# Routing of a batch moved one projection chunk later, first expert weights prepared during the last chunk

## The diff under test

For every batch but the last, two chunks instead of one now stand ahead of the row matmul (L952), chunk 2 ahead of the slot matmuls (L960), and chunk 3 is cut in two: rows 0 and 1 ahead of the gathering matmuls (L968), rows 2 and 3 behind them. The first chunk of o of the next batch is loaded and split one step of the loop earlier, which takes one more case (more == "next") out of the loop. For the last batch two expert tiles instead of one stand ahead of the row matmul, and the low part of an expert tile is made earlier in VectorE's order, the first gelu ahead of the square root in ScalarE's. The first two tiles of W1 and W2 lie now where o_raw0 and o_hi0/o_lo0 lay, so that they are loaded once the low part of chunk 2 is made, and split once chunk 2 is used; before, both waited for the last chunk. The biases are at a place of their own.

```diff
--- before.py
+++ after.py
@@ -742,9 +742,14 @@
         self.G = 4
         self.K = H // self.G
         self.wo_hi, self.wo_lo = r("wo_hi", [P, H, D], F32R), r("wo_lo", [P, H, D], F32R)
-        self.o_raw = [r(f"o_raw{s}", [P, self.G, N]) for s in range(2)]
+        self.raw_at, self.split_at = [0, 0], [0, 0]
+        self.o_raw = [None, None]
+        for s in range(2):
+            self.raw_at[s] = r.at
+            self.o_raw[s] = r(f"o_raw{s}", [P, self.G, N])
         self.o_hi, self.o_lo = [None, None], [None, None]
         for s in range(2):
+            self.split_at[s] = r.at
             self.o_hi[s], self.o_lo[s] = r(f"o_hi{s}", [P, self.G, N], F32R), r(f"o_lo{s}", [P, self.G, N], F32R)
         self.end = r.at
         self.o_v = o_dram.rearrange("(h b) p n -> p h b n", b=B)
@@ -824,16 +829,24 @@
     NS = 4 + 4 + 1 + 5 + T + 1 + 1 + T + 1 + 3 + 1
 
     def batches(eng, body):
-        with eng.Fori(0, B - 1) as b:
+        with eng.Fori(0, B - 2) as b:
             body(b, True)
+        body(B - 2, "next")
         body(B - 1, False)
 
     def wait_used(eng):
         eng.wait_ge(chunk_used, B * K + 2)
 
+    def wait_raw_free(eng):
+        eng.wait_ge(lo_split, B * K - 1)
+
+    def wait_split_free(eng):
+        eng.wait_ge(chunk_used, B * K + 1)
+
     ex_sync, ex_gpsimd, ex_scalar, ex_tensor, ex_vector = experts(
-        nc, at, banks, zsel_hi, zsel_lo, place, weight, base_dram, (wait_used, zsel_lo_done, place_done, base_stored),
-        w1, b1, w2, b2, out)
+        nc, at, chunks, r, banks, zsel_hi, zsel_lo, place, weight, base_dram,
+        (wait_used, wait_raw_free, wait_split_free, zsel_lo_done, place_done, base_stored), w1, b1, w2, b2, out)
+    assert r.at <= nc.sbuf_usable_end, r.at
 
     with nc.Block() as block:
         @block.sync
@@ -850,12 +863,14 @@
 
             def body(b, more):
                 if more:
-                    for k in range(K):
+                    for k in range(1, K):
                         load_o(b + 1, k)
                         if k == 1:
                             load_x(b + 1)
+                    if more != "next":
+                        load_o(b + 2, 0)
                 else:
-                    for f in range(EARLY):
+                    for f in range(EARLY + 2):
                         first(f)
                 sp.wait_ge(base_ready, b * T + T)
                 sp.dma_start(base_dram[bass.ds(b, 1)].rearrange("o p t d -> p (o t) d"), x1[:]).then_inc(base_stored, 16)
@@ -869,6 +884,7 @@
             sp.wait_ge(wo_lo_split, K)
             load_x(0)
             first, rest = ex_sync(sp)
+            load_o(1, 0)
             batches(sp, body)
             rest()
 
@@ -881,17 +897,20 @@
 
             def body(b, more):
                 if more:
-                    high(b + 1, 0)
                     high(b + 1, 1)
                 else:
-                    first(-1)
+                    first(0)
                 act.wait_ge(step, b * NS + 9)
                 nc.scalar.activation(sd[:], ve[:], ACT.Sqrt).then_inc(sd_ready, 1)
                 if more:
                     high(b + 1, 2)
                     high(b + 1, 3)
+                    if more == "next":
+                        first(-1)
+                    else:
+                        high(b + 2, 0)
                 else:
-                    for f in range(EARLY):
+                    for f in range(1, EARLY):
                         first(f)
                 act.wait_ge(zsel_ready, b + 1)
                 nc.scalar.activation(zsel_hi[:, :, bass.ds(b * P, P)], banks[6][:, :].rearrange("p (c s) -> p c s", c=C),
@@ -902,6 +921,7 @@
             for k in range(1, K):
                 chunks.high_first(act, k)
             first, rest = ex_scalar(act)
+            high(1, 0)
             batches(act, body)
             rest()
 
@@ -924,11 +944,12 @@
 
         @block.tensor
         def _(pe):
-            def chunk(b, k, first=False):
-                pe.wait_ge(lo_split, b * K + k + 1)
+            def chunk(b, k, first=False, rows=range(T)):
+                if rows[0] == 0:
+                    pe.wait_ge(lo_split, b * K + k + 1)
                 if first:
                     pe.wait_ge(wo_lo_split, k + 1)
-                for t in range(T):
+                for t in rows:
                     if k == 0 and not first:
                         pe.wait_ge(x1_ready, b * T + (t - 2))
                     n = 0
@@ -939,29 +960,32 @@
                             n += 1
                     if k == K - 1 and t < T - 1:
                         last.then_inc(acc_ready, 1)
-                last.then_inc(chunk_used, 1)
+                if rows[-1] == T - 1:
+                    last.then_inc(chunk_used, 1)
 
             def body(b, more):
                 if more:
                     chunk(b + 1, 0)
+                    chunk(b + 1, 1)
                 else:
                     pe.wait_ge(x1_ready, B * T + 1)
                     first(0)
+                    first(1)
 
                 pe.wait_ge(diag_ready, b * T + T)
                 nc.tensor.matmul(banks[4 if more else 6][:, :], ones, diag[:], start=True, stop=True).then_inc(row_ready, 1)
                 if more:
-                    chunk(b + 1, 1)
+                    chunk(b + 1, 2)
                 else:
-                    first(1)
+                    first(2)
 
                 pe.wait_ge(sel_ready, b + 1)
                 nc.tensor.matmul(banks[5 if more else 6][:, 0:T], before, sel[:], start=True, stop=False)
                 nc.tensor.matmul(banks[5 if more else 6][:, 0:T], ones, selcum[:], start=False, stop=True).then_inc(slot_ready, 1)
                 if more:
-                    chunk(b + 1, 2)
+                    chunk(b + 1, 3, rows=range(0, T // 2))
                 else:
-                    first(2)
+                    first(3)
                 pe.wait_ge(onehot_ready, b * T + T)
                 for c in range(C):
                     for t in range(T):
@@ -972,9 +996,7 @@
                     last = nc.tensor.transpose(banks[7][:, t * P:(t + 1) * P], onehot[:, t, :], m("ident"))
                 last.then_inc(place_ready, 1)
                 if more:
-                    chunk(b + 1, 3)
-                else:
-                    first(3)
+                    chunk(b + 1, 3, rows=range(T // 2, T))
 
             for k in range(K):
                 chunk(0, k, first=True)
@@ -1014,6 +1036,8 @@
                     did(v.bn_aggr(mv[:, t], stats[:, t]))
                 after()
                 did(v.tensor_scalar(ve[:], mv[:, :, 1], EPS, None, ALU.add))
+                if not more:
+                    first(0)
                 dve.wait_ge(sd_ready, b + 1)
                 did(v.reciprocal(y[:], sd[:]))
                 after()
@@ -1034,15 +1060,13 @@
                     did(v.tensor_tensor_reduce(out=junk[:], in0=z2[:, t], in1=wr_all[:], scale=1.0, scalar=0.0,
                                                op0=ALU.mult, op1=ALU.add, accum_out=wraw[:, t:t + 1]))
                 after()
-                if not more:
-                    first(0)
                 did(v.tensor_scalar(wcol[:], wraw[:], br_all[:, 0:1], None, ALU.add))
                 did(v.tensor_scalar(weight[:, bass.ds(b, 1), :], wraw[:].rearrange("p (o t) -> p o t", o=1), br_all[:, 0:1], None, ALU.add))
                 after()
                 for t in range(T):
                     v.tensor_scalar(diag[:, t * P:(t + 1) * P], m("ident"), wcol[:, t:t + 1], None, ALU.mult).then_inc(diag_ready, 1)
                 if not more:
-                    first(1)
+                    first(2)
                 dve.wait_ge(row_ready, b + 1)
                 for t in range(T):
                     after()
@@ -1085,30 +1107,28 @@
             rest()
 
 
-def experts(nc, at, banks, zsel_hi, zsel_lo, place, weight, base_dram, routed, w1, b1, w2, b2, out):
-
-
-
-
-
-
-
-    wait_used, zsel_lo_done, place_done, base_stored = routed
+def experts(nc, at, chunks, tail, banks, zsel_hi, zsel_lo, place, weight, base_dram, routed, w1, b1, w2, b2, out):
+
+
+
+    wait_used, wait_raw_free, wait_split_free, zsel_lo_done, place_done, base_stored = routed
     r = Region(nc, at)
+    raw, split, apart = Region(nc, chunks.raw_at[0]), Region(nc, chunks.split_at[0]), Region(nc, chunks.raw_at[1])
     GB = 4
     NG = B // GB
-    w1_raw, w2_raw = ([r(f"{n}{s}", [P, 512]) for s in range(2)] for n in ("w1_raw", "w2_raw"))
-    w1_hi, w1_lo, w2_hi, w2_lo = ([r(f"{n}{s}", [P, 512], F32R) for s in range(2)] for n in ("w1_hi", "w1_lo", "w2_hi", "w2_lo"))
-    b1_sb = r("b1_sb", [P, FT])
-    b2_all = r("b2_all", [P, D])
+    w1_raw, w2_raw = ([raw(f"{n}{s}", [P, 512]) for s in range(2)] for n in ("w1_raw", "w2_raw"))
+    w1_hi, w1_lo, w2_hi, w2_lo = ([split(f"{n}{s}", [P, 512], F32R) for s in range(2)] for n in ("w1_hi", "w1_lo", "w2_hi", "w2_lo"))
+    assert raw.at <= chunks.raw_at[1] and split.at <= chunks.split_at[1]
+    b1_sb = tail("b1_sb", [P, FT])
```

(17 more changed lines are left out.)

## The program it belongs to

```python
x = x + attention(layernorm(x)) @ ... @ Wo        # x: (8, 512, 512); o: 16 heads of 128
x = x + ffn(layernorm(x), W_r, b_r, W1, b1, W2, b2)

def ffn(x, ...):
    K = 128
    weights = einsum('bsd,do->bso', x, W_r).squeeze(-1) + b_r
    topk_vals, topk_idx = top_k(weights, K)
    threshold = topk_vals[:, -1]
    sel_mask = weights > threshold[:, None]
    xg = take_along_axis(x, topk_idx[..., None], axis=1)
    h = gelu(einsum('bkd,df->bkf', xg, W1) + b1)       # W1: 512 x 2048
    blk = einsum('bkf,fd->bkd', h, W2) + b2            # W2: 2048 x 512
    gate = topk_vals > threshold[:, None]
    vals = blk * (take_along_axis(weights, topk_idx, axis=1) * gate)[..., None]
    return zeros_like(x).at[bidx, topk_idx].add(vals) + x * (~sel_mask)[..., None]
```

## The kernel as it stood

| | before |
|---|---|
| median of three runs | 2683.9 us (2683.03 to 2686.14) |
| profiled execution | 2683.84 us, its span 2682.0 us |
| PE busy | 2502.1 us, 93% |
| DVE / ACT / POOL busy | 1824.0 / 1415.5 / 1596.4 us |
| projection matmuls L937 | from 1996.3 to 2452.9 us of the span |
| chain that ended last, L937 | 9% |

### One profiled run, no edit

The page is one execution under the profiler, slowest core; times in us unless marked ns, Lnnn a source line. Parts: engine busy times, 40 slices in busy tenths (PEclk is TensorE's granted clock), DMA queues, the critical chain, the costliest instruction groups (busy, mean ns, idle before and its releaser), DMA issues. The chain is left out here.

```text
span 2682.0 us, 48953 instructions
## 1 busy us (share of the span) xinstructions
PE 2502.1 (93%) x12944; PEld 2070.0 (77%) x12944; DVE 1824.0 (68%) x6021; ACT 1415.5 (53%) x3938; POOL 1596.4 (60%) x1177
## 2 busy tenths in 40 slices
PE   4799999999999999999999999999968888878998
PEld 3688888888888888888888888888856777766876
DVE  6487787777877778778787787877854444554124
ACT  6466656666666666666665666656542122221442
POOL 0377777776777767677677777767733323332442
PEclk9899999999999999999999999999989999999999
DMA  3112222121221212212122222222234332321356
GB/s 115 54 52 71 63 55 66 51 70 52 65 67 51 70 51 66 67 51 70 53 64 59 62 67 55 63 59 63 55 109 166 105 106 94 132 103 51 110 165 211
DMA packets 145627, 211.71 MB, mean 79 GB/s; under 512 B 14912, under 2 KB 56128, under 8 KB 144576
## 3 DMA queue, kind: packets, MB, share of 16 engines
q1 hardware_dynamic: 145600, 211.37, 26.7%
HBM read 93.87 MB, written 50.33 MB: 54 GB/s over the span
## 5 line engine op out<-in xcount | busy, mean ns | idle before, releaser
L463 PE MATMUL bank<-xt_hi,w_hi 128*128 (+1 forms) x1536 | 612.8, 399 | 4.5 <-DVE causal_h L728 3.7
L463 PE MATMUL bank<-xt_lo,w_hi 128*128 (+1 forms) x1536 | 601.1, 391 | 0.0
L463 PE MATMUL bank<-xt_hi,w_lo 128*128 (+1 forms) x1536 | 600.4, 391 | 0.0
L436 POOL TENSOR_TENSOR qk_lo<-s_full,qk_hi 128x512 fp32r<-128x512 f32 x256 | 330.5, 1293 | 258.8 <-ACT qk_hi L556 258.5
L424 POOL TENSOR_TENSOR cosed<-s_full,rope 128x512 f32<-128x512 f32 x256 | 329.1, 1289 | 177.6 <-ACT s_full L545 177.5
L432 POOL TENSOR_TENSOR s_full<-cosed,s_swap 128x512 f32<-128x512 f32 x256 | 329.4, 1287 | 36.7
L463 PEld LDWEIGHTS bank<-xt_hi,w_lo 128*128 128x128 f32 x1536 | 289.1, 188 | 63.2
L780 POOL TENSOR_TENSOR o_lo<-o_raw,o_hi 128x2048 fp32r<-128x2048 f32 x32 | 146.6, 4582 | 318.9 <-ACT o_hi L880 270.6
L463 PEld LDWEIGHTS bank<-xt_hi,w_hi 128*128 128x128 f32 x1536 | 289.4, 188 | 58.0 <-DVE causal_h L728 4.0
L571 ACT ACTIVATE bank<-bank,shift 128x512 f32<-128x512 f32 (+3 forms) x512 | 261.9, 511 | 134.0 <-DVE bank L631 134.0
L429 POOL TENSOR_TENSOR s_swap<-s_swap,rope 128x512 f32<-128x512 f32 x256 | 330.2, 1290 | 0.6 <-DMA s_swap<-s_full 0.5
(11 more groups left out here) (170 smaller groups left out, 5831.3 us busy)
## 6 DMA issues: line engine op xcount, KB each, us to landing
s_swap<-s_full SPq DMA_DIRECT2D x512, 128.0 KB, 2.3
o_scratch<-o_sb SPq DMA_DIRECT2D x128, 256.0 KB, 2.0
o_raw<-o_scratch SPq DMA_DIRECT2D x32, 1024.0 KB, 6.2
xin<-in_L_attn_x SPq DMA_DIRECT2D x16, 1024.0 KB, 5.4
w_raw<-in_L_ffn_W SPq DMA_DIRECT2D x64, 256.0 KB, 3.6
base_scratch<-x SPq DMA_DIRECT2D x8, 1024.0 KB, 4.6
base<-base_scratch SPq DMA_DIRECT2D x32, 256.0 KB, 4.3
out<-base SPq DMA_DIRECT2D x32, 256.0 KB, 2.4
```

The source lines that it names most:

```text
L436: nc.gpsimd.tensor_tensor(qk_lo[k][:], s_full[k][:], f32(qk_hi[k][:]), ALU.subtract).then_inc(lo_done[k], 1)
L463: last = nc.tensor.matmul(banks[QB[k]][:, :], w[k][:, c, :], v[:, bass.ds(b, 1), c, :], start=(n == 0), stop=(n == 3 * C - 1))
```

## Forecast, written ahead of the run

The prediction took TensorE to set the time in the output projection. It summed 64 us for the projection, less 5 at the one-hots, plus 6 in the last batch: 65 us, so 2619 us, range 2608 to 2638.

## Measured

| | before | after |
|---|---|---|
| median of four runs | 2683.49 us (2683.03 to 2686.14) | 2614.75 us (2612.03 to 2615.07) |
| profiled execution, its span | 2683.84, 2682.0 us | 2615.07, 2613.2 us |

What follows compares the result with a forecast made beforehand.

Steps and rivals of the forecast that it cites:

- The term for the projection, 64 us: Output projection: chunk 1 ahead of the row matmul removes the wait and the slow restart, 51 + 13 = 64 us.
- 51 us of waits: At the row matmul, TensorE idles 7.3 us for the late diagonal in each of seven batches, 50.9 us in all.
- 13 us of slow restart: Behind each row matmul's stop TensorE is slow for a while, estimated 1.9 us a batch, 13 us in all.
- The loss at the one-hots, 5 us: Behind the slot matmul, a GpSimd split can stretch VectorE's small operations: 0 to 2 us a batch, 5 us lost in all.
- The gain in the last batch, 6 us: Last batch: splitting expert weights ahead removes TensorE's 8.5 us wait, but the diagonal then sets the row matmul; 6 us gained.
- ScalarE's gelu and its table: Last batch: the diagonal, behind these, sets the row matmul, with two expert tiles ahead; within the 6 us gain, not sized separately.

## Looking back

### Why the prediction was right in size, and where two of its terms were not

**The main cause.** The row matmul spreads a batch's router scores, which VectorE first lays on a diagonal, for the ranking. Ahead of it the routing of a batch had one chunk of the next batch's projection beside it on TensorE, 10.9 us, and its diagonal was ready about 18 us after the chunk began. TensorE stood for 7.3 us in each of seven batches, 50.9 us. Behind each stop it also ran at half rate for a while. The change puts a second chunk ahead of the row matmul, which covers the 7.3 us with 3.4 us to spare, and both costs go: the projection fell from 456.6 to 392.3 us, 64.3 of the 68.7 us gained. With that reordering alone the kernel took 2616.99 us against 2685.25; with the whole change but this one chunk put back behind the row matmul it took 2681.3, and the waits were back.

**The term for the projection, 64 us, was right**, step by step: 51 us of waits and 13 us of slow restart, read from two stretches of the same steps, from a row matmul to the seventh matmul behind it (4.17 us behind a stop, 2.23 us in the last batch, where no stop stood before it). In the kernel after, they take 2.26 us. The granted clock of TensorE shows the same. The row gives PE, PEld, DVE, ACT and POOL busy (instructions), the granted clock and the DMA, in the kernel before, from the row matmul on:

```profile
2122.69:2126.86 4.17, 4.17 (x8) 2.68 (x9) 1.98 (x5) 0.00 (x0) 0.00 (x0) 0.54 0.00 0
```

The clock 0.54 of full speed is nearly all of the time at the lower level, 1.2 GHz. The Trainium skill, "TensorE: Matmul & The Clock Gate", section "What's actually happening", has the array at 1.2 GHz after idling, and the trace agrees.

**The stop is half contention.** The prediction named GpSimd's split as what stretches the diagonal, and left it at that. The timeline of the kernel before shows it:

```profile
2117.45 4.52 POOL L780 TENSOR_TENSOR o_lo<-o_raw,o_hi 128x2048 fp32r<-128x2048 f32 x1 [6.26 <-ACT o_hi L880]
2117.65 4.99 DVE L1043 TENSOR_SCALAR diag<-misc,wcol 128x128 f32<-128x128 f32 x4
```

And all 32 of these operations (ns min/median/max):

```profile
L1043 DVE TENSOR_SCALAR diag<-misc,wcol x32: 273/274/4400, 2059.1 to 2473.1; 128x128 f32<-128x128 f32 x32
```

The four small operations begin 0.2 us after GpSimd's split and end 0.7 us after it. The first alone takes 4.40 us and ends 0.1 us after the split, the others take 0.27 us each; in the last batch, with GpSimd idle beside them, the four take 0.88 us. With the diagonal made on ScalarE instead, in the old order, it took 1.28 us beside the same split, the waits fell from 50.9 to 24.9 us, and the kernel took 2653.73 us against 2685.25. So by this run contention explains 26 of the 50.9 us, and too little work beside the chain the rest. The change leaves the contention in place (5.10 us after in the batch looked at) and covers it. The Trainium skill, "SBUF — State Buffer", section "Who interferes with whom", says that VectorE in a mode with two ports, which operations like these (tensor_scalar) can enter, and GpSimd use one pair of ports, and that whichever issues first holds it for the whole instruction while the other waits. The 4.40 us of the first operation, up to the end of the split, agree with it; which mode the operation was in no run shows.

**The loss at the one-hots, 5 us, was wrong: it was 0.** The one-hots are VectorE's small operations between the slot matmuls and the gathering matmuls. The prediction feared that GpSimd's split would stretch them as it stretches the diagonal. In this order the split comes too late: it waits for ScalarE's high part, and that for the end of chunk 2, after which the slot matmuls follow at once. All 32 one-hot operations took 335 to 348 ns; in the batch looked at they end 0.3 us before the split begins, and 4.1 us before TensorE asks for them. The half chunk placed between the two groups is more than enough; but it is not useless, for with chunk 3 whole behind the gathering TensorE stopped for 1.4 us in each of seven batches and the kernel took 2624.24 us, 9.5 us more.

**The gain in the last batch, 6 us, was too large: 3.4 us were measured**, and not all of it for the reason given. The 8.5 us wait for the first split weights did go, and so did a slow restart behind it that the prediction had not counted: the first fourteen steps of the experts took 6.11 us at a granted clock of 0.53, and take 3.30 us after. But the row matmul still came 19.9 us after the projection, where it was 20.8, because the diagonal was not earlier. The prediction did name ScalarE's gelu and its table, and that the diagonal would set the row matmul; what it did not price is how late that makes the diagonal, a stop of 4.9 us, and what this stop brings behind it. The chain of ScalarE in the kernel after:

```profile
2391.70 0.69 ACT L1268 ACTIVATE hid<-bank,b_sb 128x512 f32<-128x512 f32 x1 [6.71 <-PE bank L1307]
2392.42 0.63 ACT L1270 ACTIVATE hid_hi<-hid 128x512 fp32r<-128x512 f32 x1
2392.96 0.62 ACT L1260 ACTIVATE w_hi<-w_raw 128x512 fp32r<-128x512 f32 x1
2393.60 1.28 ACT L904 ACT_TABLE_LOAD   x1
2394.89 0.21 ACT L904 ACTIVATE sd<-ve 128x4 f32<-128x4 f32 x1
```

The root's input was there at 2391.60 us. It waited for the gelu, two copies and 1.28 us of table load, and the root came 3.3 us late; a second load of 1.28 us brought the gelu back. VectorE was late as well: its score operations take 0.68 us each, but of the four here, which run beside GpSimd's weight splits (from 2398.88 us on), the last three took 1.56, 1.53 and 1.62 us, 2.7 us more in all. That the splits are what stretches them is read from the timeline and was not tested.

The Trainium skill, "ScalarE: Activation LUTs", section "What ACT_TABLE_LOAD costs", gives about 1283 ns for the load and 1380 ns of draining on top; the load agrees, but between the end of the copy before it and the root pass only 1.3 us here, so no draining of that length shows, and the measurement decides. Then the clock. These two rows are of the kernel after, behind the 4.9 us stop and behind a later one of 2.6 us:

```profile
2407.83:2412.68 4.85, 4.85 (x10) 3.15 (x10) 3.18 (x8) 0.00 (x0) 0.00 (x0) 0.50 0.00 2
2429.26:2434.00 4.74, 4.74 (x14) 3.72 (x15) 0.57 (x1) 0.89 (x2) 2.52 (x2) 0.64 0.33 103
```

Counted from the end of the projection to the first expert matmul behind the gathering, TensorE had done four expert tiles in 41.4 us where they had done three in 39.0; a tile was 5.65 us there, so 3.3 us were ahead. The second slow stretch took 1.6 us of it (twelve matmuls in 4.48 us against 2.85), and other waits for GpSimd's weight parts 1.1 us (4.3 against 3.2 us). That leaves 0.6 us. Most of the gain that was measured, 3.4 us, is an effect that the prediction did not have, told of below: the steady tiles became 0.11 us shorter, about 3.1 us for the 28 that were left. The two make 3.7 us, 0.3 more than measured. With ScalarE's root put ahead of the first gelu, and VectorE's low part of that tile moved back to match, the row matmul came 17.8 us after the projection, behind a stop of 0.6 us, both slow stretches were gone, and this part took 219.3 us instead of 225.3. So that order, with the clock behind it, cost 6.0 us in this one execution: 2.2 us by the later row matmul and 3.8 us by the two slow stretches.

**The total was closer than its terms.** The forecast was 65 us and 68.7 were measured. The prediction took off 5 us for the one-hots that were not lost, and added 2.6 us too much for the last batch, so the two errors partly cancelled, which is luck; 1.1 us more lie ahead of the projection. That the last batch came out even at 3.4 us is luck too, as most of it comes from the shorter steady tiles.

### What to carry to other kernels

Where two streams of work alternate on TensorE, compare the length of the side chain up to each hand-over with the work that stands beside it; a fixed stop per turn went away here by moving a hand-over one unit later, and the gain was the stop plus the slow restart, read at both speeds from the trace. Look at what stretches the chain as well: half of this stop was four small VectorE operations behind one GpSimd operation. When a chain is moved to where another function of ScalarE runs, let the chain's own function go first if its input is ready about then; a late small operation there cost more in clock than in waiting.

### What the runs showed of the hardware that was not expected

**The length of a stop alone does not tell whether the clock falls.** Over the next 4 to 5 us behind a stop of 1.4 us it stayed at 1.00, and so it did behind one of 2.1 us; behind 3.6 us it was 0.57, behind 7.3 us 0.54. Behind a stop of 2.60 us it was 0.64 in the kernel after, where a stop of 4.9 us and a slow stretch that ended some 17 us back lay ahead of it. In the kernel with the root first, the same stop of 2.60 us, from the same wait, had only a stop of 0.6 us in that place ahead of it:

```profile
2421.92:2426.60 4.68, 4.68 (x20) 3.86 (x21) 0.66 (x2) 2.20 (x4) 2.55 (x2) 1.00 0.34 110
```

Why the two differ is open; these runs show only that they do.

**Steady expert tiles became shorter by 2%, and their matmuls by 1%.** Here is one line of matmuls (ns min/median/max) of the kernel before and of the kernel after:

```profile
L1318 PE MATMUL bank<-w_lo,hid_hi x128: 388/393/398, 2471.6 to 2663.2; 128*128 128x512 f32 x128
```

```profile
L1340 PE MATMUL bank<-w_lo,hid_hi x128: 387/389/396, 2394.4 to 2594.6; 128*128 128x512 f32 x128
```

From tile to tile it was 5.55 us before (2545.07 to 2550.62) and 5.44 us after (2471.85 to 2477.29), with no stop in either. The three kernels with the old place of the expert weights in SBUF have medians of 393 to 396 ns on these lines, and the five with the new place 389 or 390, whatever their projection's order. The place of the operands is the difference that is left in a steady tile, but it was not changed alone, so it is argued and not shown.
